# Attention values computed in two double blocks instead of four single ones

### Which function is being tuned?

```python
x = x + relu(x @ Wd_b.T + bd) @ Wu_b.T + bu            # Wd_b, Wu_b made per sequence
h = layernorm(x) * g1 + b1
q, k, v = split(h @ W_qkv.T + b_qkv)                   # 16 heads of 16
attn = softmax(q @ k.T / sqrt(16))
x = x + ((attn @ v) @ W_o.T + b_o) * a1
h = layernorm(x) * g2 + b2
x = x + (gelu_tanh(h @ W_f1.T + b_f1) @ W_f2.T + b_f2) * a2
```

### What does the change do?

The groups of `values` of heads 0 to 3 and 4 to 7 move from the slots n = 6 and n = 10 into the slot n = 8; the group of heads 8 to 11 moves from the slot n = 14 to a place directly ahead of that of heads 12 to 15, behind one more `max_pair`. Step 7 of `mlp_out` moves from the slot n = 8 to n = 6. No instruction is added or removed.

```diff
                     score_pair(i, n)
                     if n >= LAG and more:
                         max_pair(i + 1, n - LAG)
-                    if n in (6, 10, 14):
-                        values(i, (n - 6) // 4, 0)
-                        values(i, (n - 6) // 4, 1)
-                    if c >= 0 and n in (0, 2, 4, 8):
-                        mlp_out(c, (4, 5, 6, 6, 7)[n // 2])
+                    if n == 8:
+                        for s in range(2):
+                            for t in range(TT):
+                                values(i, s, t)
+                    if c >= 0 and n <= 6:
+                        mlp_out(c, 4 + n // 2)
                     if a >= 0 and n == 2:
                         h2_transpose(a)
                     if a >= 0 and n == 12:
...
                 if more:
                     max_pair(i + 1, NH - LAG)
-                values(i, SET - 1, 0)
-                values(i, SET - 1, 1)
+                for s in range(2, SET):
+                    for t in range(TT):
+                        values(i, s, t)
                 if more:
                     max_pair(i + 1, NH - LAG + 2)
```

### Where does the old version spend its time?

How to read it: one execution, slowest core, us unless ns; L and a number is a source line. 1 busy time by engine, 2 the same in 40 slices (tenths; PEclk the granted TensorE clock), 3 DMA queues, 4 the chain that set the end, 5 groups by cost and what they waited for, 6 DMA issues and landing times.

```text
span 373.4 us, 6622 instructions
## 1 busy us (share of the span) xinstructions
PE 319.2 (86%) x2624; PEld 243.3 (65%) x2624; DVE 199.2 (53%) x384; ACT 213.7 (57%) x425; POOL 106.6 (29%) x108
## 2 busy tenths in 40 slices
PE   0688684999998598289989989989989989999976
PEld 0234133888888258156966976966967967967876
DVE  0131227455895365755646758758748748711643
ACT  0311013547556656463965975976966976886451
POOL 4000225633543100780043044044044044043210
PEclk9999989899999779657989999999999999999999
DMA  7999997079997616602622623724714701001000
GB/s 267 426 414 420 419 416 323 2 190 205 214 262 317 228 32 101 151 3 49 93 32 76 118 34 95 107 29 105 106 20 111 110 10 56 4 3 56 2 28 30
DMA packets 17646, 52.88 MB, mean 142 GB/s; under 512 B 2880, under 2 KB 5184, under 8 KB 14032
## 3 DMA queue, kind: packets, MB, share of 16 engines
q1 hardware_dynamic: 17616, 52.47, 49.7%
HBM read 41.82 MB, written 10.50 MB: 140 GB/s over the span
## 4 chain that ended last, share of the span: by engine, by line
PE 55%; DMA 19%; ACT 10%; DVE 6%; SPq 4%; issue 3%; POOL 2%; DVEq 0%; ACTq 0%; POOLq 0%
PE PS L871 28%; PE PS L994 9%; DMA qk_scr<-qk_parts 8%; PE PS L982 6%; DMA ring<-wdelta_in 6%; DMA xT<-x_feat 5%; PE PS L963 4%; ACT probs L602 3%; SPq L250 3%; PE PS L902 2%; ACT h2T_hi L454 2%; ACT h2T_f L454 2%; PE PS L1004 2%; DVE X L735 1%; PE PS L1073 1%
## 5 line engine op out<-in xcount | busy, mean ns | idle before, releaser
L710 DVE TENSOR_REDUCE negmax<-PS 128x2 f32<-128x512 f32 x128 | 82.4, 686 | 49.5 <-PE PS L963 47.5
L602 ACT ACTIVATE probs<-PS 128x512 f32<-128x512 f32 x128 | 69.6, 600 | 36.2 <-PE PS L982 34.2
L982 PE MATMUL PS<-q_stack,k_stack 49*128 49x256 f32 x256 | 35.4, 358 | 8.7 <-ACT probs L602 6.7
L871 PE MATMUL PS<-h2T_hi,wf_hi 128*128 128x256 f32 x128 | 39.9, 311 | 2.1 <-DVE h2T_lo L650 2.1
L871 PE MATMUL PS<-wf_hi,g_hi 128*128 128x256 f32 x128 | 39.0, 305 | 1.0 <-DVE g_lo L650 1.0
L994 PE MATMUL PS<-probs,v_all 128*32 128x256 f32 x512 | 38.6, 424 | 0.2 <-ACT probs L602 0.2
L1073 PE MATMUL PS<-ring,hbd 128*32 128x512 f32 x128 | 26.4, 708 | 14.1 <-DMA base<-base_in 11.0
L982 PEld LDWEIGHTS PS<-q_stack,k_stack 49*128 49x128 f32 x256 | 21.4, 206 | 25.6 <-ACT probs L602 13.9
L871 PE MATMUL PS<-h2T_lo,wf_hi 128*128 128x256 f32 x128 | 36.6, 286 | 0.0
L871 PE MATMUL PS<-h2T_hi,wf_lo 128*128 128x256 f32 x128 | 36.6, 286 | 0.0
L963 PE MATMUL PS<-k_stack,q_stack 48*128 48x256 f32 x256 | 31.2, 324 | 5.8 <-ACT h2T_f L454 5.6
(11 more groups left out here) (112 smaller groups left out, 671.8 us busy)
## 6 DMA issues: line engine op xcount, KB each, us to landing
ring<-wdelta_in SPq DMA_DIRECT2D x16, 1024.0 KB, 17.6
qk_scr<-qk_parts SPq DMA_DIRECT2D x8, 1024.0 KB, 7.3
q_stack<-qk_scr SPq DMA_DIRECT2D x48, 128.0 KB, 4.7
k_stack<-qk_scr SPq DMA_DIRECT2D x48, 128.0 KB, 5.2
wf_f<-wf_in SPq DMA_DIRECT2D x2, 1024.0 KB, 10.1
a<-a_scr SPq DMA_DIRECT2D x8, 256.0 KB, 3.4
out<-X SPq DMA_DIRECT2D x7, 256.0 KB, 2.7
xT<-x_feat SPq DMA_DIRECT2D x1, 1024.0 KB, 10.1
```

The source lines that it names most:

```text
L602: act.activation(probs[s % 2][:, j].rearrange("p t q -> p (t q)"), bank(S_BANKS[n % 3]), ACT.Exp, scale=DH ** -0.5).then_inc(exp_done, 1)
L710: dve.tensor_reduce(negmax[:, :, r * NE * G + e * G + g], bank2(banks[n % len(banks)]), AX.X, ALU.max, negate=True).then_inc(sm_read, 1)
L871: m = pe.matmul(out_, lhs[a], rhs[c], start=first and i == 0 and a == c == 0, stop=last and i == n - 1 and a == 1, **kw)
L982: m = pe.matmul(PS[:, S_BANKS[(n + r) % 3], t * P:(t + 1) * P], k_stack[i % 2][row:row + MROW + 1, e, g, t * 128:(t + 1) * 128], q_stack[i ...
```

### What were the times without the change?

| | |
|---|---|
| measured | 375.15 us |
| profiled execution, its own time | 375.17 us |
| its span | 373.4 us |
| TensorE (PE) busy | 319.2 us (86%) |
| ScalarE (ACT) busy | 213.7 us (57%) |
| VectorE (DVE) busy | 199.2 us (53%) |
| GpSimd (POOL) busy | 106.6 us (29%) |
| mean granted TensorE clock | 0.945 of full speed |

### What was predicted before the run?

TensorE was taken to bound the attention loop; 8.4 us in sequences 1 to 6, 0.5 us in sequence 0 and 0.7 us in sequence 7 made 9.6 us, less a little taken back: 384.3 us, range 380 to 388 us.

### Did it help?

Slower: a run takes 3.1% more time than it did.

The changed kernel takes 384.99 us (median of 4 runs, 383.66 to 386.44) against 374.0 us beside it (4 runs, the three told above and a fourth): a ratio of 1.0312, with a 95% interval of 1.0213 to 1.0412. All ratios here are worked out from the fast runs, leaving out a slow one in each of two experiments, and so differ a little from the quotient of the medians. The profiled execution is the longest of the four, 386.44 us; its span is 384.7 us against 373.4 us.

What follows compares the result with a forecast made beforehand.

Steps and rivals of the forecast that it cites:

- TensorE sets the pace of the attention loop: Sequences 1 to 6: TensorE runs almost without a gap, so any wait put into a slot lengthens the run.
- The wait for the exponential of head 10 in slot 12: Scores of slot 12: answer takes 1.23 us against 0.69 us of TensorE work, a new wait of about 0.54 us.
- The exponentials of heads 8 and 9 end before TensorE leaves the double block: Double block in slot 8: these exponentials start later but still end before TensorE leaves it; no wait was counted.
- The wait between the two adjacent max pairs: End of sequence: row maximum of head 10 takes about 1.18 us against 0.35 us of work, new wait about 0.83 us.
- Joining the values saves next to nothing: Groups of values, 1.00 us each on TensorE: the change removes no work, so grouping them saves next to nothing.
- Sequence 0, 0.5 us, and sequence 7, 0.7 us: Added time outside sequences 1 to 6: perhaps 0.5 us in sequence 0, less TensorE-bound; 0.7 us in 7, without max pairs.
- the loop's term: Sequences 1 to 6: new waits add 1.4 us in each, 8.4 us together.
- Later waits could take the loss back: MLP operand and second layer norm waits shrink, absorbing most of 1.4 us per sequence; about 377 us; within 2%: 0.25.

### Why was the prediction right?

The main cause of the 3.1% is shown: two groups of attention values, each 1.00 us of TensorE work, had stood between work that TensorE hands to ScalarE or VectorE and its next work, which needs their answer. Moved together with other groups, they left two bare places, and TensorE now waits 0.46 us and 0.79 us in each of sequences 2 to 6. With both places covered again (one group put back at the end, half a step of the MLP moved into slot 10) and the double block of values in slot 8 kept, the kernel took 375.03 us, 1.0069 times the kernel before, and a full-clock sequence 27.49 us, against 28.63 us changed and 27.42 us before.

- **TensorE sets the pace of the attention loop.** Right. Its busy time in a full-clock sequence stayed at 26.2 to 26.3 us, and the sequence lengthened by 1.21 us of idle time. The Trainium skill, Perfetto Trace Analysis, Optimization Strategy, says to find the gaps on the engine that is being optimized and to ask which semaphore ends them; here the trace agrees: the two new gaps, 1.25 us together, stand beside a lengthening of 1.21 us.
- **The wait for the exponential of head 10 in slot 12, forecast at 0.54 us.** Right: the scores of slot 12 start 1.19 us behind those of slot 10, against 0.68 us of work, 0.51 us more, of which the trace names 0.46 us as idle. With the values of heads 0 to 7 alone put back into their two slots (and the MLP step that had moved with them), a sequence took 0.48 us less.
- **The exponentials of heads 8 and 9 end before TensorE leaves the double block.** Missed, without harm. The second of them ends at 317.29, 0.41 us after TensorE has gone on to the next scores (316.88). That still is 0.13 us before head 10 needs ScalarE, so nothing waits for it; with a margin this small, that the term came out as nothing is in part luck.
- **The wait between the two adjacent max pairs (scores for the row maxima of the next sequence) at the end, forecast at 0.83 us.** Right: the second starts 1.18 us behind the first, as forecast, 0.79 us of it idle. With the values of heads 8 to 11 alone put back to their old place, a sequence took 0.71 us less and the kernel was at 1.0147 times the kernel before.
- **Joining the values saves next to nothing.** Mis-sized. Two groups in one block take 1.86 to 1.87 us, not 2.00, so the two double blocks give back 0.27 us in a sequence. About half of that, 0.14 us, is lost again in small steps, 0.08 us of it where the max pair behind the wait of slot 12 passes on after 0.42 us and not after 0.34. The net is 1.21 us in a sequence where 1.4 us were forecast. That was measured in sequences 2 to 6; sequence 1, for which the same 1.4 us were forecast, took 36.35 us in place of 36.73, with a granted clock of 0.75 in place of 0.72.
- **Sequence 0, 0.5 us, and sequence 7, 0.7 us.** Sequence 7 measured 0.75 us (24.81 to 25.56). Sequence 0 was mis-sized: from its first scores to its transposes it took 21.16 us in place of 18.52, 2.6 us more, with a granted clock of 0.62 in place of 0.72. Its four groups of values ran in two blocks of 3.64 us, both at the lower clock level; before, the last two had run at the higher level and taken 1.00 us each, so about 1.6 of the 2.6 us are the clock in that one block. The rest was not separated.
- **The clock.** Not foreseen. Two middle sequences ran partly at the lower level and took 1.6 and 1.5 us more than their neighbours, and the tail took 33.62 us at 0.95 in place of 32.09 at full clock; the kernel before had one such sequence, 1.9 us. In the two profiled executions, 11.3 us apart, the clock from sequence 2 on makes 3.1 us and the waits 6.8. So that the total of 384.99 us came 0.7 us from the forecast of 384.3 is partly luck: the loop's term was too large and the clock's was missing, and the forecast set out from 375.15 us, where the runs of the kernel before beside it have a median of 374.0. The step itself was forecast at 9.2 us and measured at 11.0.
- **Later waits could take the loss back.** They didn't: the wait for the transposed second layer norm in sequences 2 to 6 was 0.98 to 0.99 us in both kernels, and the time was nowhere near the 377 us of that case.

### What carries over to other kernels?

On an in-order engine that is nearly full, independent work is worth most between a request to another engine and the instruction that needs the answer. Before grouping like with like, write down for every such place the time from request to answer (here 1.19 us for scores, exponential, next scores, and 1.18 us for max pair, row maximum, next max pair) and the work that stays between; the shortfall times the number of rounds is a first estimate of the loss (here 1.34 us in a sequence, of which 1.21 came). If a grouping is wanted all the same, move other work into the place that it left: 0.90 us of MLP in slot 10 removed the wait of 0.46 us while the values stayed together.

### What was not expected of the hardware?

- Two groups of 16 recorded matmuls with 32-column weights take 1.86 us in one block and 2 x 1.00 us in two: so a switch to and from matmuls of another shape costs about 0.14 us (an estimate from this difference), without any wait in the profile.
- In the changed kernel the granted clock fell from the 2.4 GHz to the 1.2 GHz level behind the wait of 0.99 us in sequences 3 and 5 but not in 4 and 6, where the same wait stood in the same order; the slow stretch lasted 3 to 4 us and the sequence took 1.5 to 1.6 us longer. In one profiled execution each, it fell in one middle sequence with only the values of heads 8 to 11 put back, in two with only the MLP work moved into slot 10, and in none with only the values of heads 0 to 7 put back or with both waits covered. The Trainium skill, TensorE: Matmul & The Clock Gate, A second HAM failure mode: psum-queue depth-cycling, tells of another kernel in which frequent short idles between groups of matmuls made the clock swing between its two levels. That it swings is seen here. Over all runs the mean granted clock was 0.937 in the changed kernel (4 runs, 0.933 to 0.946), 0.947 in the kernel before (13 runs, 0.940 to 0.958) and 0.947 with both waits covered (10 runs, 0.941 to 0.950). That fits new waits that also cost some clock, but the ranges overlap and no run shows it by itself.
